# A narrow column window at a fixed step for each edge tile of a graph layer

### Which function is being tuned?

```python
# x [1024, 512] f32; src, dst [16384]; dst sorted; dst = 1024 * u**2
def gnn(H, W, bias, edge_row, edge_col, edge_val):
    HW = H @ W
    out = segment_sum(edge_val[:, None] * HW[edge_col], edge_row, 1024)
    return relu(out + bias)

def ffn(xf):                      # 16 experts, 512 -> 32 -> 512
    tw = routing_weights(xf, Wr, br, Wgate, bgate)
    out = 0
    for e in range(16):
        out += tw[:, e:e + 1] * ((silu(xf @ W1[e]) * (xf @ W3[e])) @ W2[e])
    return out

x = x + gnn(layernorm(x), W, bias, src, dst, edge_weight)
x = x + ffn(layernorm(x))
```

### What does the change do?

Each tile now has a window of its own, `w` columns wide, that begins `step` columns after that of the tile before it in its group; all windows of a group lie in one PSUM bank. Windows are given in columns and no longer in nodes. Groups have up to four tiles (eight in the first batch), which makes 35 groups instead of 53. The widths of the 16 batches sum to 2,352 columns instead of 3,168, those of all groups' banks to 9,640 instead of 11,200. In the first of the three parts, each tile after the first of a group is multiplied in two pieces, the columns that overlap the window before it and the `step` fresh ones. A tile's base is its group's base plus its step, which takes a table (`shift`) and one more operation for each size of group. The check for the general path looks at both ends of a tile's range, and that path starts from zeros.

```diff
-SHAPE = [(8, 8), (8, 16), (8, 24), (4, 20)] + [(2, 16)] * 2 + [(2, 20)] * 2 + [(2, 24)] * 2 + [(2, 32)] * 2 + [(2, 36)] * 4
-GROUPS = [(b * BT + i, k, w) for b, (k, w) in enumerate(SHAPE) for i in range(0, BT, k)]
+
+SHAPE = [(8, 0, 40), (4, 0, 72), (4, 8, 80), (4, 16, 88), (4, 24, 112), (4, 32, 112), (4, 32, 144), (4, 48, 136),
+         (4, 56, 152), (4, 56, 176), (4, 64, 184), (4, 72, 224), (4, 80, 216), (4, 88, 224), (2, 88, 184), (2, 96, 208)]
+
+GROUPS = [(b * BT + i, k, s * (k - 1) + w) for b, (k, s, w) in enumerate(SHAPE) for i in range(0, BT, k)]
 NG = len(GROUPS)
 GROUP_OF = [g for g, (_, k, _) in enumerate(GROUPS) for _ in range(k)]
 LAST = [GROUP_OF[b * BT + BT - 1] for b in range(NB)]
-WMAX = max(w for _, w in SHAPE)
-WC = WMAX * SH
-NKW = N // WMAX + 1
+WA = max(w for _, _, w in GROUPS)
+WM = max(w for _, _, w in SHAPE)
+NKW = (NC - SH + SH - 1) // WM + 1
...
-CHUNK = [BT if w <= 20 else BT // 2 for _, w in SHAPE]
+CHUNK = [BT if w <= 160 else BT // 2 for _, _, w in SHAPE]
...
+            for b, (k, s, _) in enumerate(SHAPE):
+                g.iota(shift[:, b * BT:(b + 1) * BT], pattern=[[0, BT // k], [s, k]], base=0, channel_multiplier=0,
+                       allow_small_or_imprecise_dtypes=True).then_inc(S["c_shift"], 1)
...
-            for g, (t0, size, win) in enumerate(GROUPS):
+            for g, (t0, size, _) in enumerate(GROUPS):
                 q = t0 // BT
+                step, w = SHAPE[q][1:]
                 pe.wait_ge(S["mov_ready"], CHUNK_OF[t0 + size - 1] + 1)
                 if g >= HB:
                     pe.wait_ge(S["add_done"], g - HB + 1)
...
                         else:
                             pe.wait_ge(S["rest_done"], q + 1)
                     for t in range(t0, t0 + size):
-                        ins = pe.matmul(bank[2 + g % HB][:, 0:win * SH], statn[:, q % 3, part, t % BT, :],
-                                        moving[:, t % MR, 0:win * SH], start=part == 0 and t == t0,
-                                        stop=part == 2 and t == t0 + size - 1)
+
+                        first, fresh = (t - t0) * step, w - step if part == 0 and t > t0 and step else w
+                        for a, b in ((0, fresh), (fresh, w)):
+                            if a < b:
+                                ins = pe.matmul(bank[2 + g % HB][:, first + a:first + b], statn[:, q % 3, part, t % BT, :],
+                                                moving[:, t % MR, a:b], start=part == 0 and t == t0,
+                                                stop=part == 2 and t == t0 + size - 1)
...
-                                ALU.min).then_inc(S["based"], 1)
+                                ALU.min).then_inc(S["base_ready"], 1)
+                v.wait_ge(S["base_ready"], i + 1)
+                v.wait_ge(S["c_shift"], NB)
+                v.tensor_tensor(base_t[:, t0:t1].rearrange("p (g i) -> p g i", i=size),
+                                shift[:, t0:t1].rearrange("p (g i) -> p g i", i=size),
+                                base8[:, g0:g1].unsqueeze(2).broadcast_to([P, g1 - g0, size]), ALU.add)\
+                 .then_inc(S["based"], 1)
                 v.wait_ge(S["based"], i + 1)
-                link(v.tensor_tensor(col2[:, t0:t1, :].rearrange("p (g i) d -> p g i d", i=size),
-                                     combs[:, t0:t1].rearrange("p (g i) -> p g i", i=size).unsqueeze(3)
-                                     .broadcast_to([P, g1 - g0, size, 2]),
-                                     base8[:, g0:g1].unsqueeze(2).unsqueeze(3).broadcast_to([P, g1 - g0, size, 2]),
-                                     ALU.subtract))
+                link(v.tensor_tensor(col2[:, t0:t1, :], combs[:, t0:t1].unsqueeze(2).broadcast_to([P, t1 - t0, 2]),
+                                     base_t[:, t0:t1].unsqueeze(2).broadcast_to([P, t1 - t0, 2]), ALU.subtract))
...
-                w = GROUPS[g][2] * SH
+                w = GROUPS[g][2]
...
-                w = SHAPE[t0 // BT][1] * SH
+                w = SHAPE[t0 // BT][2]
...
+            for i in range(1, len(BY_SIZE)):
+                group_bases(i)
             parts(1, 0)
             move(1)
             parts(1, 1)
-            for i in range(1, len(BY_SIZE)):
-                group_bases(i)
             x_stats((0, 1)).then_inc(S["std_req"], 1)
             onehots(2)
             parts(2, 0)
-            for c in (2, 3):
-                move(c)
+            move(2)
...
+                if q == 5:
+                    v.wait_ge(S["spanned"], 4)
+                    v.tensor_reduce(missm[:, :], miss[:, :, :].rearrange("p a t -> p (a t)"), AX_X, ALU.max)\
+                     .then_inc(S["spanned"], 1)
+                    v.tensor_reduce(spanm[:, :], span[:, :], AX_X, ALU.max).then_inc(S["spanned"], 1)
+                if q == 6:
+                    v.wait_ge(S["spanned"], 6)
+                    v.tensor_scalar(kwin[:, :], kwin[:, :], spanm[:, 0:1], None, ALU.is_le).then_inc(S["spanned"], 1)
+                if q == 7:
+                    v.wait_ge(S["spanned"], 7)
+                    v.tensor_reduce(nwin[:, :], kwin[:, :], AX_X, ALU.add).then_inc(S["spanned"], 1)
                 if q == 8:
-                    v.wait_ge(S["spanned"], len(BY_SIZE) + 1)
-                    v.tensor_reduce(spanm[:, :], span[:, :], AX_X, ALU.max).then_inc(S["spanned"], 1)
+                    v.wait_ge(S["spanned"], 8)
+                    v.scalar_tensor_tensor(nwin[:, :], missm[:, :], 0.0, nwin[:, :], ALU.is_gt, ALU.mult)\
+                     .then_inc(S["spanned"], 1)
                 if q == 9:
-                    v.wait_ge(S["spanned"], len(BY_SIZE) + 2)
-                    v.tensor_scalar(kwin[:, :], kwin[:, :], spanm[:, 0:1], None, ALU.is_le).then_inc(S["spanned"], 1)
-                if q == 10:
-                    v.wait_ge(S["spanned"], len(BY_SIZE) + 3)
-                    v.tensor_reduce(nwin[:, :], kwin[:, :], AX_X, ALU.add).then_inc(S["spanned"], 1)
-                if q == 11:
-                    v.wait_ge(S["spanned"], len(BY_SIZE) + 4)
-                    v.tensor_copy(nbody[:, :], nwin[:, :]).then_inc(S["nbody_done"], 1)
+                    v.wait_ge(S["spanned"], 9)
+                    v.tensor_scalar(nbody[:, :], nwin[:, :], 1.0, None, ALU.add).then_inc(S["nbody_done"], 1)
```

More of the change, by code:

```diff
@@ L62 @@
 BY_SIZE = runs(lambda u: u[1])
-BY_WINDOW = runs(lambda u: u[2])
 def gnn_ffn(nc, x, src, dst, edge_weight, w_gnn, bias_gnn, w_r, b_r, w_gate, b_gate, w1, w3, w2, out):
@@ L83, in gnn_ffn @@
         KB = 1024
-        adj_at = region("adj_region", 34048)
-        adj = at("adj", [P, NC + WC], F32, adj_at)
+        adj_at = region("adj_region", 34 * KB)
+        adj = at("adj", [P, NC + WA], F32, adj_at)
         xTh = at("xTh", [P, 2, K, HT * P], F32R, adj_at)
@@ L98, in gnn_ffn @@
         gated = at("gated", [P, K, HT * P], F32, aT_at + 16 * KB)
-        hist_at = region("hist_region", 27 * KB)
+        hist_at = region("hist_region", 26 * KB)
         statn = at("statn", [P, 3, 3, BT, P], BF16, hist_at)
-        moving = at("moving", [P, MR, WC], BF16, hist_at + 18 * KB)
+        moving = at("moving", [P, MR, WM], BF16, hist_at + 18 * KB)
         gTh = at("gTh", [P, K, HT * P], F32R, hist_at)
@@ L137, in gnn_ffn @@
         iota_lo = sb("iota_lo", [P, P], BF16)
-        iota_win = sb("iota_win", [P, WC], BF16)
+        iota_win = sb("iota_win", [P, WM], BF16)
         tie = sb("tie", [P, G, G], F32)
@@ L145, in gnn_ffn @@
         tmax_row = sb("tmax_row", [1, ET], F32)
-        span = sb("span", [1, ET], F32)
         spanm = sb("spanm", [1, 1], F32)
-        wrow = sb("wrow", [1, ET], F32)
-        kwin = sb("kwin", [1, NKW + 1], F32)
+        missm = sb("missm", [1, 1], F32)
+        kwin = sb("kwin", [1, NKW], F32)
         nwin = sb("nwin", [1, 1], F32)
@@ L171, in gnn_ffn @@
         gp = sb("gp", [P, NGR, G], F32)
-        gt = sb("gt", [P, NGR, G, G], F32)
-        eq = sb("eq", [P, NGR, G, G], F32)
+        gt_at = region("gt_region", 1280)
+        gt = at("gt", [P, NGR, G, G], F32, gt_at)
+        shift = at("shift", [P, ET], F32, gt_at)
+        base_t = at("base_t", [P, ET], F32, gt_at + 512)
+        eq_at = region("eq_region", 1536)
+        eq = at("eq", [P, NGR, G, G], F32, eq_at)
+        wrow = at("wrow", [1, ET], F32, eq_at)
+        miss = at("miss", [1, 2, ET], F32, eq_at + 512)
+        span = sb("span", [1, ET], F32)
         rank = sb("rank", [P, NGR, G], F32)
@@ L185, in gnn_ffn @@
                    hw_ready hw_hi hw_lo split_hi split_lo nbody_done
-                   edge_copied w1_done parts_done onehot_done based offs_done spanned norm_ready stat_done rest_done
+                   edge_copied w1_done parts_done onehot_done c_shift base_ready based offs_done spanned norm_ready stat_done rest_done
                    mov_ready grp_done add_done g_shift g_in g_rest g_out g_add
@@ L305, in _ @@
                    allow_small_or_imprecise_dtypes=True).then_inc(S["c_iota"], 1)
```

(41 more changed lines are left out.)

### What did one profiled run look like?

How to read it: one execution, slowest core, us unless ns; L and a number is a source line. 1 busy time by engine, 2 the same in 40 slices (tenths; PEclk the granted TensorE clock), 3 DMA queues, 4 the chain that set the end, 5 groups by cost and what they waited for, 6 DMA issues and landing times.

```text
span 220.7 us, 3344 instructions
## 1 busy us (share of the span) xinstructions
PE 200.7 (91%) x1147; PEld 158.3 (72%) x1147; DVE 152.1 (69%) x336; ACT 98.9 (45%) x236; POOL 34.2 (15%) x71
## 2 busy tenths in 40 slices
PE   2444599999999998999999999999999999999993
PEld 1334486777777666888888888778886788776882
DVE  7997998999999963424236995969834896264322
ACT  7867999999877513233221002261223630132100
POOL 6520000000000005999000000490000000000000
PEclk9999999999999999999999999999999999999999
DMA  5930510000000500040000000000000002200022
GB/s 166 386 110 0 159 37 0 3 0 1 3 0 17 177 0 1 4 157 33 0 3 0 0 1 0 3 0 0 0 0 0 3 0 95 95 3 0 1 95 95
DMA packets 5969, 9.11 MB, mean 41 GB/s; under 512 B 1344, under 2 KB 1728, under 8 KB 5952
## 3 DMA queue, kind: packets, MB, share of 16 engines
q1 hardware_dynamic: 5808, 8.83, 11.9%
q10 hardware_dynamic: 144, 0.07, 0.1%
HBM read 6.80 MB, written 2.10 MB: 40 GB/s over the span
## 4 chain that ended last, share of the span: by engine, by line
PE 84%; DVE 12%; ACT 1%; issue 1%; DVEq 0%
PE bank L593 20%; PE bank L719 20%; PE bank L684 13%; PE bank L649 10%; PE bank L805 10%; PE bank L712 3%; DVE statn L935 2%; PE bank L749 2%; DVE stats L962 2%; DVE moving L983 2%; PE bank L790 1%; DVE wgl L948 1%; DVE onehot L925 1%; PE bank L619 1%; PE bank L760 1%
## 5 line engine op out<-in xcount | busy, mean ns | idle before, releaser
L684 PE MATMUL bank<-moving,statn 128*128 128x288 bf16 (+5 forms) x384 | 44.9, 263 | 5.0 <-DVE moving L983 5.0
L684 PEld LDWEIGHTS bank<-moving,statn 128*128 128x128 bf16 x384 | 30.4, 105 | 19.2 <-issue 9.2
L459 ACT ACTIVATE statn<-onehot,w_res 128x128 bf16<-128x128 bf16 x128 | 39.3, 399 | 0.7 <-DVE onehot L925 0.3
L719 PE MATMUL bank<-hwh,aTh 128*128 128x512 f32 x64 | 26.1, 407 | 1.0 <-DVE aTl L900 1.0
L900 DVE TENSOR_TENSOR aTl<-bank,aTh 128x512 fp32r<-128x512 f32 x16 | 10.5, 688 | 22.2 <-ACT aTh L388 22.2
L719 PE MATMUL bank<-hwl,aTh 128*128 128x512 f32 x64 | 25.1, 393 | 0.0
L719 PE MATMUL bank<-hwh,aTl 128*128 128x512 f32 x64 | 24.9, 390 | 0.0
L976 DVE TENSOR_TENSOR adj<-adj,bank 128x288 f32 (+5 forms) x53 | 19.3, 365 | 3.9 <-PE bank L684 2.6
L935 DVE TENSOR_TENSOR statn<-onehot,w 128x1024 bf16<-128x1024 bf16 x32 | 21.6, 682 | 0.1
L388 ACT CAST aTh<-bank 128x512 fp32r<-128x512 f32 x16 | 8.9, 587 | 23.2 <-PE bank L712 23.2
L983 DVE TENSOR_TENSOR moving<-iota_win,col 128x1152 bf16<-128x1152 bf16 (+4 forms) x25 | 16.7, 673 | 0.5 <-issue 0.5
(11 more groups left out here) (158 smaller groups left out, 381.2 us busy)
## 6 DMA issues: line engine op xcount, KB each, us to landing
x_sb<-in_x_dram SPq DMA_DIRECT2D x8, 256.0 KB, 7.4
out_dram<-y_sb SPq DMA_DIRECT2D x8, 256.0 KB, 2.0
stage<-in_L_gnn_W_dram SPq DMA_DIRECT2D x1, 1024.0 KB, 7.5
stage<-in_L_ffn_W_dram SPq DMA_DIRECT2D x1, 1024.0 KB, 5.5
biasb<-in_L_gnn_bias_dram SPq DMA_DIRECT2D x1, 256.0 KB, 5.0
dst_i<-in_dst_dram ACTq DMA_DIRECT2D x1, 64.0 KB, 2.2
src_i<-in_src_dram SPq DMA_DIRECT2D x1, 64.0 KB, 2.0
ew<-in_edge_weight_dram SPq DMA_DIRECT2D x1, 64.0 KB, 2.3
```

Of the source, the lines that this page charges most:

```text
L459: ins = act.activation(statn[:, b % 3, 2, i, :], onehot[:, b, i, :], ACT.Copy, scale=w_res[:, 1, b * BT + i:b * BT + i + 1])
L684: ins = pe.matmul(bank[2 + g % HB][:, 0:win * SH], statn[:, q % 3, part, t % BT, :], moving[:, t % MR, 0:win * SH], start=part == 0 and t ...
L719: ins = pe.matmul(abank(("gnn", t))[:, :], a[:, cb, s * P:(s + 1) * P], bb[:, cb, :], start=first and m == 0, stop=last and m == 2)
```

### How fast was the old version?

| | before |
|---|---|
| median of 3 runs | 223.84 us (222.55 to 224.1) |
| profiled execution, its time / its span | 222.46 / 220.7 us |
| TensorE, VectorE, ScalarE, GpSimd busy | 91%, 69%, 45%, 15% |
| L684, matmuls of the edge tiles | x384, 44.9 us busy |
| L976, additions to `adj` | x53, 19.3 us busy |
| L983, `moving` | x25, 16.7 us busy |
| L459, third part of `statn` (ScalarE) | x128, 39.3 us busy |
| granted TensorE clock | 1.00 throughout |

### What was expected?

TensorE was taken to carry the chain between about 28 and 83 us, with VectorE and ScalarE almost as full. Gains of 5 + 1 - 0.5, about 6 us, gave 217.8 us, range 214.8 to 220.8 us.

### Did it help?

New time over old: 0.9738, so faster.

| | before | after |
|---|---|---|
| median of 6 runs | 224.09 us (222.55 to 225.18) | 218.35 us (216.84 to 218.8) |
| ratio, 95% interval | | 0.9738 (0.9692 to 0.9785) |
| span of the profiled execution | 220.7 us | 215.8 us |
| TensorE, edge tiles (L684, after L697) | x384, 44.9 us busy | x464, 33.9 us busy |
| VectorE, additions (L976, after L992) | x53, 19.3 us | x35, 15.2 us |

A forecast was written before the change was run, and what follows sets the result against it.

The forecast's parts named there:

- fewer columns for TensorE: Edge-tile matmuls of batches 3 to 15: window widths sum to 2,160 columns instead of 2,784, 6.2 us less TensorE work.
- The price of 0.42 ns a column: TensorE's cost per matmul column, from groups of six matmuls: 0.35 us at 128 columns, 0.75 us at 288.
- The short pieces: Splitting the first part adds 80 short TensorE matmuls, priced at 25 ns each, about 1.2 us at the most.
- VectorE: the saving: Moving operands and additions on VectorE: 7 us less work, so VectorE keeps up with TensorE.
- The early stretch: Before 36 us, where VectorE holds TensorE back: shorter by 0.5 to 1.5 us despite three added tile-base operations.
- ScalarE was to stop 0.5 us of the gain: ScalarE, saturated at 50 to 55 us, stops some of the early batches' gain; 0.5 us taken off.
- 5 + 1 - 0.5 us: The forecast's sum: TensorE's net 5 us, 1 us from VectorE's early part, less 0.5 us for ScalarE; about 6 us.

### Why was the prediction right, and which of its terms were not?

The forecast was 217.8 us (214.8 to 220.8), and the changed kernel took 218.35 us instead of 224.09 us. It named the cause that the runs confirm, fewer columns for TensorE. That the total came so close is in part luck, as four smaller terms were off in both directions.

**The main cause: fewer columns for TensorE.** A batch is 8 edge tiles. From batch 4 to batch 15 the chain of waits is TensorE's alone in the changed kernel, and this stretch shrank from 50.2 to 44.3 us. The groups of edge tiles in it took 27.9 us before and 22.1 us after, by the chain (two of the 48 groups before, which the chain passes by, taken at 0.35 us like those beside them); the 552 columns saved there, 24 matmuls for each, are 5.5 us of these 5.8 us at 0.417 ns a column. With the groups and steps of the changed kernel but the old window widths (496 of the 552 columns put back) the stretch took 48.8 us, and the kernel 222.38 us. The price of 0.42 ns a column, read from groups of 128 and of 288 columns, gave 5.0 us for those columns; 4.5 us were measured. In the Trainium skill, "TensorE: Matmul & The Clock Gate", section "Back-to-back issue gap", the isolated gap of one matmul at the full clock is its columns over 2.4 GHz plus 2.5 ns. That is 0.417 ns a column, and the slope between the two widths of this trace agrees (0.40 us for 6 x 160 columns).

**The short pieces cost next to nothing.** The forecast put the 80 extra pieces at 25 ns each and wrote "about 1.2 us at the most"; 80 x 25 ns are 2.0 us, so its 1.2 us does not follow from its price. Neither was paid. In the stretch, the groups of edge tiles took 1.7 us more than their columns before, with 288 matmuls, and 1.4 us more after, with 356. A group of 15 matmuls (12 windows of 224 columns, three of them in two pieces) took 1.16 us, and its columns alone are 12 x 224 x 0.417 ns = 1.12 us; at windows of 112 columns it was 0.64 us against 0.56 us. That is 13 to 27 ns a piece if the whole difference is put down to the three pieces; but a group of six unsplit matmuls of 288 columns also took 0.03 us above its columns. So the stretch lost 5.9 us (5.5 for columns, 0.3 for what groups take above them, 0.1 for the products between) and not the 4.5 us that the forecast's own terms give for it (552 columns, less 68 pieces at 1.2 us / 80 = 15 ns).

**VectorE: the saving was right, its place was not.** VectorE was spared 7.4 us in additions and moving operands, where 7 us were forecast; 6.0 us of them lie between 34 and 83 us (30.3 to 24.3 us). With these 6 us put back alone, the stretch grew by 0.5 us and the kernel took 217.89 us, within the spread of the changed kernel's runs. But VectorE had to be able to follow: with narrow windows and groups of two tiles the stretch took 47.7 us and the kernel 220.93 us. In that kernel additions and moving operands keep VectorE busy for no longer (29.3 us against 30.1 us), yet TensorE waits for its moving operand. So narrow windows alone saved 2.5 us of the stretch, groups of four at almost the old widths 1.4 us, and both together 5.9 us. The 3.4 us that the longer groups add to the narrow windows are, by an estimate from the chain's rows, about 1.0 us for products that stand in twos between short groups, and by difference 2.4 us for waiting, of which the profile lists 0.9 us. With VectorE adding one group later the stretch was 0.75 us shorter (46.9 us), but the median moved by 0.2 us only. What the waiting is made of stays open; the register loads of four offsets a batch, 0.73 us in the chain, are a candidate.

**The early stretch was to shorten by 0.5 to 1.5 us: this step failed.** Batch 3 began at 27.78 us instead of 27.89 us, 0.1 us earlier, and batch 4 at 33.85 us instead of 33.00 us, 0.85 us later. Two things went otherwise than forecast. First, VectorE's chain ahead of batch 3 became hardly shorter: the scaling of x that hangs on it began at 18.90 us instead of 18.44 us, and the cheaper work behind it only just made up for that. With three more operations for the tile bases there, two scalings beside them also took 0.89 and 0.94 us instead of 0.69 us; what made those slow was not tried. Second, TensorE's shorter work in batch 2 left it idle from 23.4 to 25.4 us, waiting for a rounded transpose, and it ran at the pace of its lower clock afterwards: six products took 2.53 us instead of 1.42 us. With 11 matmuls that nobody reads in that gap they took 1.46 us, batch 4 began 1.47 us earlier, and the kernel took 216.07 us, 2.3 us less than without them although it does more. The forecast had no term for the clock.

**ScalarE was to stop 0.5 us of the gain: not seen.** It is saturated from 40 to 65 us in the changed kernel (5.00 us of every 5 us), yet TensorE waited for it nowhere in the stretch. Its last scalings for the edge tiles ended at 71.35 us, 3.4 us before TensorE began the batch that needs them; before the change this lead was 5.3 us. It shrank, and was not used up.

**The sum.** 5 + 1 - 0.5 us is 5.5 us, which the forecast rounded to 6. In the profiles it was 5.9 us from batch 4 on, 0.1 us before batch 3, and in batch 3 a net loss of 1.0 us: 1.5 us lost to the lower clock, less what its narrower windows gave. So the forecast took off 1.7 us for the pieces and for ScalarE that were not lost, and was some 2.4 us too hopeful on the early stretch (1 us of gain forecast, 0.1 us had, 1.5 us lost to the clock). That these nearly cancel is luck. The medians, 5.7 us apart, hold the lower clock of both kernels: with TensorE kept busy ahead of batch 3 the kernel before takes 222.49 us and the changed one 216.07 us, 6.4 us apart.

### What carries over to other kernels?

- When one engine carries the chain over a stretch, price its work by the slope between two sizes in the chain; then ask of each other engine not whether it has time on average but whether its order of work still hands over in time. About the same VectorE load cost 0.5 us with long groups (30.1 us of additions and moving operands), and went with some 2.4 us of waiting with short ones (29.3 us).
- Making TensorE's work shorter ahead of a wait can make the gap longer. Look at the pace of the first matmuls behind it; filling the gap with matmuls that nobody reads gave 2.3 us here in the changed kernel and 1.6 us in the one before.

### What was not expected of the hardware?

- The idle gap ahead of batch 3 accounts for most of the difference between executions of one kernel here. The changed kernel's runs went from 216.84 to 218.8 us, those of the kernel before from 222.47 to 225.34 us; with the gap filled the two kernels' runs agreed within 0.03 and 0.06 us.
- The recorded mean clock of an execution is only a rough sign of it. In the kernel before, executions at a mean of 1.000 took 222.5 us and those at 0.992 took 224.1 us, but those at 0.977 took 223.9 us, one at 0.985 took 225.15 us, and with the gap filled four executions at 0.985 took 222.5 us like the others.
- The recorded granted clock can read 1.00 while the matmuls run at half pace: 0.43 us between the starts of two products of 512 columns at 29.2 to 31 us in the changed kernel, 0.23 us between those from 32.1 us on. The Trainium skill, "TensorE: Matmul & The Clock Gate", section "Seeing it yourself", warns that the recorded clock events have been observed to be unreliable; this trace agrees, and in the run with groups of two the record (0.50) and the pace (0.43 us) agree with each other.
- Next to four small GpSimd instructions (10.8 to 13.6 us) two VectorE instructions of the changed kernel ran long: scalings of 1,024 elements took 0.89 and 0.94 us, where the same ones took 0.69 us elsewhere. That the one slows the other was not tried.
